# Token rows and operands moved by 320 bytes, and 256-column products that read their moving rows in turns from both token halves

## The chip, the core and the metric

The kernel runs on one core of a Trainium2 chip. TensorE (PE, the matrix engine) multiplies a moving operand by weights that it has loaded beforehand, and adds into one of eight PSUM banks of 512 fp32 columns. VectorE (DVE), ScalarE (ACT) and GpSimd (POOL) do the rest, and the SP queue issues all DMAs. The metric is the time of one execution in microseconds on the device; several executions were timed.

## The reference, cut to what matters

One transformer layer on x, 256 tokens of 512 features, in three steps, each added to x:

```
x = x + cross_attention(layernorm(x), ctx, ctx)   # 4096 context rows + the 256 tokens as keys and values
x = x + latent_attention(layernorm(x))            # 16 heads, low-rank q and kv, rope, causal
x = x + moe(layernorm(x))                         # 32 routed experts of width 256, top 8 with
                                                  # group limits, plus a shared one of width 512
```

The expert products are computed for every token, and the routing weight (zero for most experts) is applied to the result. The shared expert is treated as two more of width 256, so there are 34.

## The kernel before

**Precision.** Every fp32 operand is split into a rounded part (`_hi`, type fp32r) and the rest (`_lo`). A product is three matmuls: hi x hi, hi x lo, lo x hi, all added into the same PSUM columns. `product` (lines 443, 446, 447) and `added` (lines 451, 454, 455, for several open sums in one bank) issue them, so nearly all matmuls have these lines. Line 1014 is the matmul of the experts' gate and up products.

**Tiles.** SP loads weights and context into `raw`, two slots of 3072 columns, in the order of use. ScalarE rounds a loaded tile into `w_hi` (line 291), VectorE makes `w_lo` (line 296). The semaphores `hi_split`, `lo_split` and `used` pass the slots round; the splits run ahead of the matmuls that use them.

**Layout.** Token rows are kept transposed: 128 features on the partitions, 256 tokens along the free dimension. `xt_hi` and `xt_lo` hold the normed token rows, four chunks of 256 columns; `operands` is one long buffer in which all other split operands live by turns (queries `q_hi`, probabilities `pt_hi`, the hidden rows `h_hi` and so on). A chunk of 256 fp32 columns is 1024 bytes in each partition, a token half of 128 columns 512 bytes. `apart`, 56 unused columns ahead of `operands`, and the 16 columns ahead of `k_hi` and `v_hi` set where they start.

**The stages on the matrix engine**, in the order of time:

- `project_q` and `project_t`: queries and keys of the tokens from `xt_hi`, 48 matmuls of 256 columns each.
- `score_group`, eight times (the score stage, 21 to 67 us): context rows are the weights, the 256 query columns move; 48 matmuls each, by `added`. Then 24 more for the new keys, and `project_values` with 512 columns.
- `times_first`, `times_new`, `times_context`, `times_last` (the context stage, 76 to 125 us): context rows are the weights, 256 columns of probabilities move; 48 matmuls per context tile, by `product`, and two of 512 columns per tile by `add_up` (lines 599 and 600) for the softmax sums.
- Projections and latent attention (to 233 us), many small products.
- Experts: the first two by `expert_rows`, then for 32 experts `gate_up` (48 matmuls of 256 columns, line 1014: the weight columns are loaded, `xt_hi` or `xt_lo` moves) and `down` (12 of 512 columns by `product`: the hidden rows in `operands` are the weights, the tile of w moves).

The order of each engine's work is written out by hand. In the expert loop gate and up of one expert run on the matrix engine while ScalarE and VectorE work on the hidden rows of the expert before, and `down` of that one follows.

Of the kernel before, what the change touches and what calls it, by code (L numbers as in the profile page):

```python
# [35 lines left out]
P = 128  # L36
T = 256
D = 512
NC = D // P
# [73 lines left out]
def perceiver_layer(nc, x, small, wq, wk, wv, wo, ctx_t, ctx_n, w_qkv, w_rope, w_mla, w_exp, out):  # L113
    with ExitStack() as ctx:
        def sb(name, shape, dt=F32):
            return ctx.enter_context(nc.sbuf_tensor(name, shape, dt))
# [7 lines left out]
        w_hi = sb("w_hi", [P, 2, SLOT], F32R)  # L124
# [10 lines left out]
        top_row = sb("top_row", [P, 2])  # L135
        row_sum = sb("row_sum", [P, 2])
        weights = sb("weights", [P, 2, NE])
        xt_hi = sb("xt_hi", [P, NC, T], F32R)
        xt_lo = sb("xt_lo", [P, NC, T], F32R)
        rope_raw = sb("rope_raw", [P, 4, 512])[:, :, :]  # L140
# [297 lines left out]
        @block.tensor  # L438
        def _(pe):

            def product(o, a, b, start, stop, told=None):

                ins = pe.matmul(o, a[0], b[0], start=start, stop=False)  # L443
                if told is not None:
                    ins.then_inc(told, 1)
                pe.matmul(o, a[0], b[1], start=False, stop=False)  # L446
                return pe.matmul(o, a[1], b[0], start=False, stop=stop)  # L447

            def added(o, a, b, start, stop, told=None):

                ins = pe.matmul(o, a[0], b[0], start=start, stop=False, skip_group_check=True)  # L451
                if told is not None:
                    ins.then_inc(told, 1)
                pe.matmul(o, a[0], b[1], start=False, stop=False, skip_group_check=True)  # L454
                return pe.matmul(o, a[1], b[0], start=False, stop=stop, skip_group_check=True)  # L455
# [7 lines left out]
            def x_chunk(t, c, at=0, n=512):  # L463

                return wcols(t, OFF[c // 2] + (c % 2) * 512 + at, n)
# [12 lines left out]
            def project_t(t, first_bank, told=None, split=None):  # L478

                for m in range(NC):  # L480
                    b = first_bank + m // 2
                    for c in range(NC):
                        if m == 0 and c % 2 == 0:
                            ready(t, c // 2)
                            if split is not None:
                                pe.wait_ge(ev_lo, split + c // 2)
                        ins = product(bank[b][:, (m % 2) * T:(m % 2) * T + T], x_chunk(t, c, m * P, P),
                                      (xt_hi[:, c, :], xt_lo[:, c, :]), c == 0, c == NC - 1,
                                      told if m == c == 0 else None)
                        if m == NC - 1 and c == 1:  # L490
                            ins.then_inc(used[0], 1)
                    if m % 2:
                        ins.then_inc(bank_full[b], 1)
# [37 lines left out]
            def score_group(j, s):  # L531

                t = Tile(j, T_CT + s)
                for pair in range(2):
                    b = 2 * (s % 2) + pair
                    if not isinstance(j, int):
                        pe.wait_ge(s_copied, j * 4 + (2 * s + pair - 3))
                    for c in range(NC):
                        if pair == 0 and c % 2 == 0:
                            ready(t, c // 2)  # L540
                        for k in range(2):
                            ins = added(bank[b][:, k * T:k * T + T], x_chunk(t, c, (2 * pair + k) * P, P),
                                        (q_hi[:, c, :], q_lo[:, c, :]), c == k == 0, c == NC - 1,
                                        used[1] if pair == c == k == 0 else None)
                        if pair == 1 and c == 1:
                            ins.then_inc(used[0], 1)
                    ins.then_inc(bank_full[b], 1)
# [56 lines left out]
            def context_chunk(t, k, m):  # L604
                return x_chunk(t, k, m * P, P)

            def times_first():

                t = Tile(0, T_CN)
                for k in range(4):  # L610
                    pe.wait_ge(ev_lo, V_P0 + min(k, 2))
                    if k % 2 == 0:
                        ready(t, k // 2)
                    if k == 3:
                        pe.wait_ge(ones_rounded, 1)
                        add_up(pt_hi[:, 0, 2:4, :], pt_lo[:, 0, 2:4, :], first=True)
                    for m in range(NC):
                        ins = product(bank[out_banks[m]][:, 0:T], context_chunk(t, k, m),
                                      (pt_hi[:, 0, k, :], pt_lo[:, 0, k, :]), k == 0, False,
                                      used[1] if k == m == 0 else None)  # L620
                    if k == 1:
                        ins.then_inc(used[0], 1)
                ins.then_inc(used[1], 1)
# [10 lines left out]
            def times_context(j, s):  # L634

                t = Tile(j, T_CN + s)
                pe.wait_ge(ev_lo, j * 2 + (V_P1 + s - 1))
                add_up(pt_hi[:, s % 2, 2:4, :], pt_lo[:, s % 2, 2:4, :])
                for k in range(4):
                    if k % 2 == 0:  # L640
                        ready(t, k // 2)
                    for m in range(NC):
                        ins = product(bank[out_banks[m]][:, 0:T], context_chunk(t, k, m),
                                      (pt_hi[:, s % 2, k, :], pt_lo[:, s % 2, k, :]), False, False)
                    if k == 1:
                        ins.then_inc(used[0], 1)
                ins.then_inc(used[1], 1)
# [8 lines left out]
            def times_last():  # L656

                s = NG - 1
                t = Tile(0, T_CN + s)
                pe.wait_ge(ev_lo, V_P1 + s - 1)  # L660
                add_up(pt_hi[:, s % 2, 2:4, :], pt_lo[:, s % 2, 2:4, :], last=True)
                for m in range(NC):
                    if m == NC - 1:
                        transpose_totals()
                    for k in range(4):
                        if m == 0 and k % 2 == 0:
                            ready(t, k // 2)
                        ins = product(bank[out_banks[m]][:, 0:T], context_chunk(t, k, m),
                                      (pt_hi[:, s % 2, k, :], pt_lo[:, s % 2, k, :]), False, k == 3)
                        if m == NC - 1 and k == 1:  # L670
                            ins.then_inc(used[0], 1)
                    ins.then_inc(bank_full[out_banks[m]], 1)
# [333 lines left out]
            def gate_up(j, s, told=None):  # L1006

                t = Tile(j, T_E + s)
                b = 2 * (s % 2)

                def gate_or_up(u, m, c, a, x):
                    k = 0 if u == 0 or c == 0 else 2
                    at = (u * NC + c) * I if k == 0 else OFF[2] + (c - 1) * I
                    return pe.matmul(bank[b + u][:, m * T:m * T + T], a[:, t.slot, at + m * P:at + m * P + P],  # L1014
                                     x[:, c, :], start=c == 0 and a is w_hi and x is xt_hi,
                                     stop=c == NC - 1 and x is xt_lo)

                for m in range(2):
                    for c in range(NC):
                        if m == 0 and c < 2:  # L1020
                            ready(t, 2 * c)
                        products = ((w_hi, xt_hi), (w_lo, xt_hi), (w_hi, xt_lo))
                        if m == 1 and c == NC - 1:
                            for u in range(2):
                                for a, x in products:
                                    ins = gate_or_up(u, m, c, a, x)
                                    if u == 1 and a is w_lo:
                                        ins.then_inc(used[0], 1)
                                ins.then_inc(bank_full[b + u], 1)
                        else:  # L1030
                            for a, x in products:
                                ins = gate_or_up(0, m, c, a, x)
                                if told is not None:
                                    ins.then_inc(told, 1)
                                    told = None
                                gate_or_up(1, m, c, a, x)
# [910 lines left out]
```

## Time and profile before

| | |
|---|---|
| median of 3 runs | 523.87 us (522.31 to 525.99) |
| the profiled execution | 522.18 us |
| its span, first to last instruction | 520.4 us |
| matmuls, and busy share of PE | 3797, 98% |
| busy share of DVE, ACT, POOL | 77%, 58%, 6% |
| DMA | 86.25 MB, mean 166 GB/s |

A group of instructions is given by its line, its engine and its operation, then output and inputs by name, shapes, count, busy time and the mean of one. The duration of a matmul contains the passage through the array, and matmuls overlap, so the mean of one is longer than the time from one start to the next. PEld is the loading of weights, which overlaps the matmul before. The inputs of a matmul are named without a mark for the moving one; the shape (128x256) is that of the moving operand, 128*128 the part of the array that is used.

### The profile page before, as it was taken

The numbers are of one execution on the slowest core, as the hardware profiler recorded it, in microseconds if no ns is written. First come the engines' busy times: TensorE is split into PE (matmuls) and PEld (weight loads), VectorE is DVE, ScalarE is ACT, GpSimd is POOL, SyncE is SP. The second block draws the span as 40 slices with busy tenths as digits, with TensorE's granted clock in tenths as the row PEclk, the third lists the DMA queues.
The fourth block names the chain that finished last, engine by engine and source line by source line (L and its number), as shares of the span: only waits on it lengthen the run. The fifth ranks groups of instructions, "written<-read, shape, count | busy, mean of one in ns | idle before, by whom it ended". The sixth has DMA issues, their size and how long they took to land.

```text
span 520.4 us, 10258 instructions
## 1 busy us (share of the span) xinstructions
PE 509.5 (98%) x3797; PEld 473.3 (91%) x3797; DVE 402.3 (77%) x627; ACT 301.6 (58%) x437; POOL 29.5 (6%) x49
## 2 busy tenths in 40 slices
PE   9999999999999999989999999999999999999997
PEld 7999999999677998969899999999999999999997
DVE  6676668987888988877887778677776877778675
ACT  5646557774367676665564665646555465655631
POOL 1000000000624113001000000000000000000000
PEclk9999999999999999999999999999999999999999
DMA  8865453564412233334546564654646556564521
GB/s 283 302 198 200 167 163 89 195 207 131 151 37 77 77 105 137 128 116 154 202 132 201 170 225 157 215 189 173 215 160 229 172 191 204 165 229 155 214 71 40
DMA packets 19460, 86.25 MB, mean 166 GB/s; under 512 B 2160, under 2 KB 2416, under 8 KB 19312
## 3 DMA queue, kind: packets, MB, share of 16 engines
q1 hardware_dynamic: 19440, 85.99, 48.9%
q8 instruction: 12, 0.20, 0.2%
q14 instruction: 8, 0.07, 0.0%
HBM read 85.46 MB, written 0.52 MB: 165 GB/s over the span
## 4 chain that ended last, share of the span: by engine, by line
PE 83%; DVE 10%; ACT 3%; DMA 2%; issue 1%; POOL 0%; DVEq 0%; SPq 0%; ACTq 0%
PE bank L1014 32%; PE bank L443 12%; PE bank L447 11%; PE bank L446 11%; PE bank L451 4%; PE bank L454 4%; PE bank L455 4%; DVE w_lo L296 2%; DMA raw<-ctx_t_dram 2%; DVE operands L323 1%; ACT w_hi L291 1%; PE bank L792 1%; PE bank L812 1%; DVE score_rows L1412 1%; DVE operands L1417 1%
## 5 line engine op out<-in xcount | busy, mean ns | idle before, releaser
L291 ACT CAST w_hi<-raw 128x768 fp32r<-128x768 f32 (+3 forms) x158 | 159.5, 1040 | 98.3 <-PE bank L1014 82.6
L296 DVE TENSOR_TENSOR w_lo<-raw,w_hi 128x1280 fp32r<-128x1280 f32 (+3 forms) x156 | 182.9, 1210 | 16.4 <-ACT w_hi L291 15.3
L1014 PE MATMUL bank<-xt_hi,w_lo 128*128 128x256 f32 x512 | 105.4, 277 | 0.0
L1014 PE MATMUL bank<-xt_hi,w_hi 128*128 128x256 f32 x512 | 105.4, 277 | 0.0
L1014 PE MATMUL bank<-xt_lo,w_hi 128*128 128x256 f32 x512 | 105.2, 277 | 0.0
L1014 PEld LDWEIGHTS bank<-xt_hi,w_hi 128*128 128x128 f32 x512 | 81.8, 188 | 2.6
L1014 PEld LDWEIGHTS bank<-xt_lo,w_hi 128*128 128x128 f32 x512 | 79.8, 188 | 0.0
L1014 PEld LDWEIGHTS bank<-xt_hi,w_lo 128*128 128x128 f32 x512 | 79.7, 188 | 0.0
L443 PE MATMUL bank<-w_hi,operands 128*128 128x512 f32 (+1 forms) x194 | 75.1, 387 | 1.5 <-DVE operands L344 1.0
L447 PE MATMUL bank<-w_hi,operands 128*128 128x512 f32 (+1 forms) x194 | 74.1, 382 | 0.0
L446 PE MATMUL bank<-w_lo,operands 128*128 128x512 f32 (+1 forms) x194 | 73.8, 380 | 0.0
L1717 DVE SCALAR_TENSOR_TENSOR first_rows<-bank,weights,first_rows 128x512 f32<-128x512 f32 x66 | 49.2, 750 | 18.9 <-PE bank L447 17.8
L1729 DVE TENSOR_TENSOR operands<-score_rows,operands 128x512 fp32r<-128x512 f32 x32 | 22.2, 692 | 40.6 <-ACT operands L1312 40.6
L451 PE MATMUL bank<-operands,w_hi 128*128 128x256 f32 x160 | 45.8, 286 | 1.5 <-DVE w_lo L296 0.9
L454 PE MATMUL bank<-operands,w_hi 128*128 128x256 f32 x160 | 44.9, 280 | 0.0
L455 PE MATMUL bank<-operands,w_lo 128*128 128x256 f32 x160 | 44.8, 280 | 0.0
L443 PEld LDWEIGHTS bank<-w_hi,operands 128*128 128x128 f32 x194 | 36.5, 188 | 7.4 <-DVE operands L344 1.1
L447 PEld LDWEIGHTS bank<-w_hi,operands 128*128 128x128 f32 x194 | 36.5, 188 | 6.8
L446 PEld LDWEIGHTS bank<-w_lo,operands 128*128 128x128 f32 x194 | 36.5, 188 | 5.3
L319 ACT ACTIVATE operands<-bank 128x512 fp32r<-128x512 f32 (+1 forms) x59 | 32.2, 576 | 14.1 <-PE bank L447 8.1
L323 DVE TENSOR_TENSOR operands<-bank,operands 128x512 fp32r<-128x512 f32 (+1 forms) x59 | 36.9, 663 | 2.8 <-ACT operands L319 2.3
L1306 ACT ACTIVATE score_rows<-bank 128x512 f32<-128x512 f32 x32 | 19.2, 600 | 32.0 <-PE bank L1014 31.9
(202 smaller groups left out, 866.7 us busy)
## 6 DMA issues: line engine op xcount, KB each, us to landing
raw<-w_exp_dram SPq DMA_DIRECT2D x34, 896.0 KB, 4.7
raw<-w_exp_dram SPq DMA_DIRECT2D x34, 640.0 KB, 5.6
raw<-ctx_t_dram SPq DMA_DIRECT2D x16, 512.0 KB, 4.5
raw<-ctx_n_dram SPq DMA_DIRECT2D x16, 512.0 KB, 4.0
raw<-w_mla_dram SPq DMA_DIRECT2D x8, 512.0 KB, 3.6
raw<-w_mla_dram SPq DMA_DIRECT2D x8, 448.0 KB, 3.8
raw<-wq_dram SPq DMA_DIRECT2D x4, 256.0 KB, 5.1
raw<-wk_dram SPq DMA_DIRECT2D x2, 512.0 KB, 7.2
```

What stands on the lines that cost most here:

```text
L291: act.copy(w_hi[:, t.slot, at:at + n], raw[:, t.slot, at:at + n]).then_inc(hi_split[k], 1)
L296: eng.tensor_tensor(w_lo[:, t.slot, at:at + n], raw[:, t.slot, at:at + n], w_hi[:, t.slot, at:at + n].bitcast(F32), ALU.subtract) \
L319: act.activation(hi, bank[b][rows, at:at + n], ACT.Copy, scale=scale).then_inc(ev_hi, 1)
L323: dve.tensor_tensor(lo, bank[b][rows, at:at + n], hi.bitcast(F32), ALU.subtract) \
L443: ins = pe.matmul(o, a[0], b[0], start=start, stop=False)
L446: pe.matmul(o, a[0], b[1], start=False, stop=False)
L447: return pe.matmul(o, a[1], b[0], start=False, stop=stop)
L451: ins = pe.matmul(o, a[0], b[0], start=start, stop=False, skip_group_check=True)
L454: pe.matmul(o, a[0], b[1], start=False, stop=False, skip_group_check=True)
L455: return pe.matmul(o, a[1], b[0], start=False, stop=stop, skip_group_check=True)
L1014: return pe.matmul(bank[b + u][:, m * T:m * T + T], a[:, t.slot, at + m * P:at + m * P + P], x[:, c, :], start=c == 0 and a is w_hi and x ...
L1717: dve.scalar_tensor_tensor(out=res[:, h, :], in0=bank[b][:, :], scalar=w, in1=res[:, h, :], op0=ALU.mult, op1=ALU.add).then_inc(res_done, 1)
```

## The change

A buffer of 80 columns (320 bytes) is put ahead of `xt_hi`, so that it and all that is allocated behind it, `operands` too, lie 320 bytes further on. In most matmuls with 256 moving columns the moving operand and the output are given as three-dimensional patterns: 16 columns of the first token half, the same 16 of the second, then the next 16 of the first, and so on. Each product still reads the same elements and writes each to the same place. The products of `project_q`, of the new keys, of `times_new` and of the latent attention keep their plain pattern, and so do those with 512 columns and `expert_rows`.

```diff
         weights = sb("weights", [P, 2, NE])
+        apart_rows = sb("apart_rows", [P, 80])
         xt_hi = sb("xt_hi", [P, NC, T], F32R)
...
+            def turns(v):
+
+                return v.rearrange("p (a n i) -> p n a i", a=2, i=16)
+
...  project_t
-                        ins = product(bank[b][:, (m % 2) * T:(m % 2) * T + T], x_chunk(t, c, m * P, P),
-                                      (xt_hi[:, c, :], xt_lo[:, c, :]), c == 0, c == NC - 1,
+                        ins = product(turns(bank[b][:, (m % 2) * T:(m % 2) * T + T]), x_chunk(t, c, m * P, P),
+                                      (turns(xt_hi[:, c, :]), turns(xt_lo[:, c, :])), c == 0, c == NC - 1,
...  score_group
-                            ins = added(bank[b][:, k * T:k * T + T], x_chunk(t, c, (2 * pair + k) * P, P),
-                                        (q_hi[:, c, :], q_lo[:, c, :]), c == k == 0, c == NC - 1,
+                            ins = added(turns(bank[b][:, k * T:k * T + T]), x_chunk(t, c, (2 * pair + k) * P, P),
+                                        (turns(q_hi[:, c, :]), turns(q_lo[:, c, :])), c == k == 0, c == NC - 1,
...  times_context; times_first and times_last alike
-                        ins = product(bank[out_banks[m]][:, 0:T], context_chunk(t, k, m),
-                                      (pt_hi[:, s % 2, k, :], pt_lo[:, s % 2, k, :]), False, False)
+                        ins = product(turns(bank[out_banks[m]][:, 0:T]), context_chunk(t, k, m),
+                                      (turns(pt_hi[:, s % 2, k, :]), turns(pt_lo[:, s % 2, k, :])), False, False)
...  gate_up
-                    return pe.matmul(bank[b + u][:, m * T:m * T + T], a[:, t.slot, at + m * P:at + m * P + P],
-                                     x[:, c, :], start=c == 0 and a is w_hi and x is xt_hi,
+                    return pe.matmul(turns(bank[b + u][:, m * T:m * T + T]), a[:, t.slot, at + m * P:at + m * P + P],
+                                     turns(x[:, c, :]), start=c == 0 and a is w_hi and x is xt_hi,
```

## Rows read from the trace of the kernel before

**Rows 1.** The page: busy time, granted clock in tenths, and the chain by line.
```profile
PE 509.5 (98%) x3797; PEld 473.3 (91%) x3797; DVE 402.3 (77%) x627; ACT 301.6 (58%) x437; POOL 29.5 (6%) x49
...
PEclk9999999999999999999999999999999999999999
...
PE bank L1014 32%; PE bank L443 12%; PE bank L447 11%; PE bank L446 11%; PE bank L451 4%; PE bank L454 4%; PE bank L455 4%; DVE w_lo L296 2%; DMA raw<-ctx_t_dram 2%; DVE operands L323 1%; ACT w_hi L291 1%; PE bank L792 1%; PE bank L812 1%; DVE score_rows L1412 1%; DVE operands L1417 1%
```

**Rows 2.** Stretches: us, busy PE, PEld, DVE, ACT, POOL, clock, DMA share, GB/s.
```profile
21.00:67.00 46.00, 45.09 (x382) 44.76 (x382) 33.27 (x38) 26.50 (x36) 0.00 (x0) 1.00 0.58 191
76.00:125.00 49.00, 48.51 (x405) 47.42 (x405) 42.88 (x44) 33.61 (x38) 0.00 (x0) 1.00 0.51 156
268.56:276.77 8.21, 8.21 (x62) 7.72 (x62) 6.83 (x9) 5.42 (x6) 0.00 (x0) 1.00 0.74 251
```

**Rows 3.** The chain in order of time: start, us, what; one expert's piece.
```profile
293.20 5.47 PE bank L1014 x48
```

**Rows 4.** Groups by form, 36 to 60 us, then 303.3 to 306.0 us.
```profile
L451 PE MATMUL bank<-operands,w_hi 128*128 128x256 f32 x69 | 19.4, 281 | 0.0
...
L1014 PE MATMUL bank<-xt_hi,w_lo 128*128 128x256 f32 x8 | 1.6, 276 | 0.0
```

**Rows 5.** One stretch of the score stage, columns as in rows 2.
```profile
33.00:66.00 33.00, 33.00 (x282) 33.00 (x281) 21.93 (x24) 18.43 (x24) 0.00 (x0) 1.00 0.57 190
```

**Rows 6.** Timeline of PE in one expert: start, us, engine, line; x2 is two merged.
```profile
301.25 0.40 PE L1014 MATMUL bank<-xt_hi,w_hi 128*128 128x256 f32 x2
...
301.95 0.28 PE L1014 MATMUL bank<-xt_hi,w_hi 128*128 128x256 f32 x1
...
303.08 0.39 PE L1014 MATMUL bank<-xt_lo,w_hi 128*128 128x256 f32 x2
...
303.76 0.28 PE L1014 MATMUL bank<-xt_lo,w_hi 128*128 128x256 f32 x1
```

**Rows 7.** Groups by form over the span, the 256-column products.
```profile
L1014 PE MATMUL bank<-xt_hi,w_lo 128*128 128x256 f32 x512 | 105.4, 277 | 0.0
...
L451 PE MATMUL bank<-operands,w_hi 128*128 128x256 f32 x160 | 45.8, 286 | 1.5 <-DVE w_lo L296 0.9 <-DVE operands L344 0.6
...
L443 PE MATMUL bank<-operands,w_hi 128*128 128x256 f32 x128 | 35.6, 278 | 0.0
...
L443 PE MATMUL bank<-xt_hi,w_hi 128*128 128x256 f32 x32 | 9.1, 284 | 0.0
```

**Rows 8.** Timeline of PE, products of 128 columns in the latent attention.
```profile
190.76 0.28 PE L446 MATMUL bank<-operands 128*128 128x128 f32 x1
190.87 0.27 PE L447 MATMUL bank<-operands 128*128 128x128 f32 x1
```

**Rows 9.** Timeline of PE, first and tenth of the down products of one expert.
```profile
298.73 0.39 PE L446 MATMUL bank<-w_lo,operands 128*128 128x512 f32 x1
...
300.79 0.39 PE L446 MATMUL bank<-w_lo,operands 128*128 128x512 f32 x1
```

**Rows 10.** Groups by form, 299.3 to 300.9 us (down), then 101 to 106 us (sums).
```profile
L447 PE MATMUL bank<-w_hi,operands 128*128 128x512 f32 x3 | 1.2, 394 | 0.0
...
L443 PE MATMUL bank<-w_hi,operands 128*128 128x512 f32 x3 | 1.2, 389 | 0.0
...
L599 PE MATMUL bank<-operands,shares 128*128 128x512 f32 x1 | 0.4, 402 | 0.0
L600 PE MATMUL bank<-operands,shares 128*128 128x512 f32 x1 | 0.4, 399 | 0.0
```

**Rows 11.** Groups in 187.56 to 187.60 us, then in 264.85 to 264.90 us.
```profile
L447 PE MATMUL bank<-w_hi,operands 128*128 128x512 f32 x1 | 0.4, 397 | 0.0
...
L1014 PE MATMUL bank<-xt_lo,w_hi 128*128 128x256 f32 x1 | 0.3, 277 | 0.0
```

**Rows 12.** Timeline of PEld: the next weight loads after those two products.
```profile
187.62 0.42 PEld L792 LDWEIGHTS bank<-operands 64*128 64x128 f32 x6 [0.36 <-DVE operands L323]
...
265.52 0.19 PEld L443 LDWEIGHTS bank<-w_hi,operands 128*128 128x128 f32 x1 [0.77 <-DVE first_rows L1717]
```

More of the change, by code:

```diff
@@ L617, in times_first @@
                     for m in range(NC):
-                        ins = product(bank[out_banks[m]][:, 0:T], context_chunk(t, k, m),
-                                      (pt_hi[:, 0, k, :], pt_lo[:, 0, k, :]), k == 0, False,
+                        ins = product(turns(bank[out_banks[m]][:, 0:T]), context_chunk(t, k, m),
+                                      (turns(pt_hi[:, 0, k, :]), turns(pt_lo[:, 0, k, :])), k == 0, False,
                                       used[1] if k == m == 0 else None)
@@ L642, in times_context @@
                     for m in range(NC):
-                        ins = product(bank[out_banks[m]][:, 0:T], context_chunk(t, k, m),
-                                      (pt_hi[:, s % 2, k, :], pt_lo[:, s % 2, k, :]), False, False)
+                        ins = product(turns(bank[out_banks[m]][:, 0:T]), context_chunk(t, k, m),
+                                      (turns(pt_hi[:, s % 2, k, :]), turns(pt_lo[:, s % 2, k, :])), False, False)
                     if k == 1:
@@ L667, in times_last @@
                             ready(t, k // 2)
-                        ins = product(bank[out_banks[m]][:, 0:T], context_chunk(t, k, m),
-                                      (pt_hi[:, s % 2, k, :], pt_lo[:, s % 2, k, :]), False, k == 3)
+                        ins = product(turns(bank[out_banks[m]][:, 0:T]), context_chunk(t, k, m),
+                                      (turns(pt_hi[:, s % 2, k, :]), turns(pt_lo[:, s % 2, k, :])), False, k == 3)
                         if m == NC - 1 and k == 1:
```

## The prediction

> **What bounds the kernel now.** I read the page first. The matrix engine is busy 98% of the 520.4 us span, the clock row shows nines throughout, and line 1014 alone holds 32% of the chain that ended last [rows 1]. The stage windows say the same of each stage: the other engines have room, the matrix engine has none. VectorE is busy 33.3 of 46 us in the score stage, 42.9 of 49 in the context stage and 6.8 of 8.2 in one expert; the DMA engines' share is 0.74 at most [rows 2]. So time changes here by what one matmul costs, times how many there are.
>
> How long is one? "Mean ns of one" is no spacing, because matmuls overlap. The chain gives it: 48 gate and up products take 5.47 us, 113.96 ns each [rows 3]. At the 2.4 GHz level 256 columns are 256/2.4 = 106.7 ns, so about 7 ns are lost per product, nearly 16 columns' time. The loss comes in two sizes. In the middle of an expert a product shows 276 ns, in the score stage 281 [rows 4]. Their spacings differ as much: 33.00 us of the score stage touch 282 products, 2.4 of which are overlap at the edge, so 33,000/279.6 = 118.0 ns [rows 5]; inside an expert six products start in 0.68 us, 113.3 ns, while the first six after the 512-column ones take 0.70 [rows 6]. I take 113.3 for the fast pace and, by the 281 ns, 117.7 for the slow one. A stream settles into one or the other, and both are above 106.7.
>
> **What the change removes, adds and moves.** No instruction, wait or DMA is added or taken; only addresses and the order of columns change. From the allocation order in the code, with sizes rounded up to 32 bytes, the weight tile now lies 64 bytes after the moving rows modulo 512, in every rewritten product. The change makes this 256. In turns of 16 columns, with the halves 512 bytes apart, the moving read goes 64 bytes forward (modulo 512) in the time in which it went 128; that is the pace of the next product's weight read, 128 columns in the time of 256. If the loss is one meeting of these two reads per product (a loss of one 64-byte piece, 6.7 ns, would fit), they now run in step, half a cycle apart, and never meet. That is my mechanism; it is inferred, no row shows a bank.
>
> Products rewritten: 512 x 3 = 1536 in gate and up, 128 x 3 = 384 in the context stage, 384 of the 160 x 3 on lines 451 to 455, and 48 of the 32 x 3 with token rows and w [rows 7]. Together 2352.
>
> What spacing is left? The bound from below is 106.7 ns. From above, no reason excludes a loss, so that bound is a rival's. The nearest row is one where the moving read is short and the weight load sets the pace: products of 128 columns with weights of the same 128 columns start 0.11 us apart [rows 8]. I take 110 ns, for the weight load stays the same and a product can't follow its predecessor faster than its weights.
>
> Gate and up: (113.96 - 110) x 1536 = 6.1 us. Score: (117.7 - 110) x 384 = 3.0 us. Context: its first group shows 278 ns [rows 7], 1 to 2 above the 276 of the fast pace, so (114 - 110) x 384 = 1.5 us. Keys: (117.7 - 110) x 48 = 0.4 us. Sum 11.0 us. With all loss gone (106.7 ns) it would be 11.2 + 4.2 + 2.8 + 0.5 = 18.7 us.
>
> What is late next: VectorE's 42.9 of 49 us in the context stage would become 42.9 of 47.5, 90%, so there a split of the next tile can come late; I give back 0.5 us. In an expert VectorE has 6.83 of about 8.0 us, which I cost at nothing, as tiles are split ahead of their use; without that cover one expert could not go below the 6.83.
>
> The 512-column products of the down projection stay as written, but their weights (the hidden rows, in the operands) move by 320 bytes, from 64 before the moving tile to 256 after. There are about 400 of them, now 229 ns apart (nine from 298.73 to 300.79 us) [rows 9]. The row with another distance is the pair on lines 599 and 600, with 402 and 399 ns against 389 to 394: some 10 ns more [rows 10], but its weights start off the 64-byte grid too. So between -1.2 us (400 x 3 ns, all at the fastest of the three) and +4 us (400 x 10). I take 0: both distances are on the grid. The other moved operands, in the projections and the latent attention, get the same small unknown, at 0.
>
> Sum: 11.0 - 0.5 = 10.5 us. Against the profiled execution, 522.18 us: 511.7. The median of the runs shown, 523.87, is 1.7 above that execution, and their spread is 3.7; I predict 512.5.
>
> **Rivals.**
>
> *Nothing changes.* The strongest evidence against me is a product that runs with no weight load beside it. A 512-column one shows 397 ns, no less than the 389 to 394 of those that have one; a 256-column one shows the fast pace's 277 [rows 11]. The loads that follow them start only after 0.36 and 0.77 us without any [rows 12]. If the moving read loses its 7 ns by itself, the new order finds the same loss: 522 to 524 us. The Trainium skill ("SBUF — State Buffer", Who interferes with whom) says that the matrix engine has two independent read ports, for moving rows and for weights, and waits on nobody; by that rule the weight read costs the moving read nothing and the time stays. The trace agrees in these two products. For me speaks that the loss has two levels in streams of the same shape, so something between the streams is in step or not. Chance 0.22.
>
> *Broken runs cost time (slower).* Each product now reads and writes 16 runs of 64 bytes where it had one. In this trace every output is unbroken, so no row prices a break. If a break costs one column's time (0.417 ns, about what is lost now per 16 columns), a product gets 16 x 0.417 = 6.7 ns longer, 2352 of them 15.7 us: 538 us. It decides from 10.5 us/(2352 x 16) = 0.28 ns per break on. The Trainium skill ("PSUM — Partial Sum Buffer", Specifications) warns that any non-contiguous access pattern there slows matmuls significantly; by it the change loses. No run so far shows it. Runs of 16 columns are long, which speaks against it. Chance 0.17.
>
> *The slow pace everywhere (slower).* If reads in step lock into the slow pace, gate and up go from 113.96 to 117.7 (5.7 us) and context from 114 to 117.7 (1.4 us): 529 us. Chance 0.11.
>
> **How the numbers follow.** My forecast has 0.50. About 1% either way is what a measurement of this kernel can tell from no change. Faster 0.50; same 0.22; slower 0.17 + 0.11 = 0.28. The range goes down to 506: removal of the whole loss (503.5) is unlikely with the weight load's pace in the way. Upward it takes in no change and the slow pace, to 531; outside lie the broken runs and a little below, 0.2 in all. My case alone: 506 to 516.
>
> **What would show it.** Right: 48 products of line 1014 in about 5.3 us instead of 5.47, score rows at about 273 ns instead of 281, an expert at 8.0 us. Wrong: 276 and 281 ns again (nothing changes); 283 ns or more on line 1014 (broken runs); 281 there (the slow pace). If the down projection's rows move from 389 to 394 ns, the shift of 320 bytes matters by itself. It would also be wrong if VectorE or a late split appears ahead of the matmuls in the chain.

## The result, and the profile after

The changed kernel takes **534.33 us** (median of 10 runs, 533.73 to 535.08), the kernel before 521.48 (10 runs beside them, 519.45 to 527.44). The ratio is 1.0242, interval 1.0212 to 1.0273: slower by 2.4%. The ratio is that of the mean times without the longest execution of the kernel before (527.44 us), which counts as a slow one. The profiled execution took 533.52 us with a span of 531.7 us, 11.3 us more than the span before. The forecast was 512.5, and the range ended at 531.

The page after, the lines that answer to [rows 1] (line 1014 is now 1019; lines 443, 446, 447 are 448, 451, 452; lines 451, 454, 455 are 456, 459, 460):

```profile
PE 522.6 (98%) x3797; PEld 486.2 (91%) x3797; DVE 402.5 (76%) x627; ACT 301.7 (57%) x437; POOL 29.5 (6%) x49
...
PEclk9999999999999999999999999999999999999999
...
PE bank L1019 35%; PE bank L448 13%; PE bank L452 12%; PE bank L451 12%; PE bank L456 4%; PE bank L459 4%; PE bank L460 4%; DVE w_lo L297 1%; PE bank L502 1%; PE bank L797 1%; DVE operands L324 1%; PE bank L817 1%; DVE score_rows L1417 1%; DVE operands L1422 1%; PE bank L778 1%
```

The same engine bounds the kernel, with the same number of matmuls and the same granted clock, and its busy time has grown by 13.1 us. VectorE's busy time has not moved (402.3 before). So the products themselves have become dearer, and most of all those of the experts, whose line has gone from 32% of the chain to 35%.

The chain in order of time after, one expert's piece (start, us, what), answers to [rows 3], and the group of that line over the span answers to [rows 7]:

```profile
304.55 5.76 PE bank L1019 x48
```

```profile
L1019 PE MATMUL bank<-xt_lo,w_hi 128*128 128x256 f32 x512 | 108.1, 282 | 0.0
```

48 products take 5.76 us instead of 5.47: 120.0 ns each instead of 114.0. In the group the mean of one, the time from its start to its modelled end, is 282 ns where it was 277.

Stretches of the span after, columns as in [rows 2]; they answer to [rows 2] and [rows 5]:

```profile
21.00:67.00 46.00, 45.92 (x383) 45.71 (x382) 32.43 (x37) 26.31 (x35) 0.00 (x0) 1.00 0.58 190
76.00:125.00 49.00, 48.91 (x392) 47.92 (x391) 41.52 (x42) 33.01 (x36) 0.00 (x0) 1.00 0.52 153
```

```profile
33.00:66.00 33.00, 33.00 (x277) 33.00 (x276) 21.89 (x24) 18.12 (x24) 0.00 (x0) 1.00 0.55 184
```

In the middle of the score stage 277 products are touched instead of 282: 33,000/(277 - 2.4) = 120.2 ns, where it was 118.0. From here on I give **spacings**: the mean distance from the start of one matmul to the start of the next over a stage, worked out from all start times of the trace, stalls left out. For the experts after it is 120.0 ns, as the chain has it. The stages then account for the difference in span (us, from start to start, before and after):

| stage | before | after | difference |
|---|---|---|---|
| gate and up, 1536 products | 175.94 | 184.80 | +8.85 |
| context, 384 | 44.63 | 46.41 | +1.78 |
| score, 384 | 46.47 | 46.43 | -0.04 |
| down (512 columns) | 92.41 | 92.93 | +0.52 |
| the two expert_rows, 96 | 12.00 | 12.18 | +0.18 |
| project_q and project_t, 96 | 11.38 | 11.59 | +0.21 |
| all else | 133.59 | 133.42 | -0.17 |

The score stage shows how a slower product can cost nothing. Its spacing rose from 117.4 to 120.0 ns, 1.0 us over 384 products, but the stage before had a wait in it. The waits of PE between 21 and 67 us before, the only row (after, there is none):

```profile
PE bank L451 <- DVE w_lo L296: 0.9, 1, 0.9
```

In [rows 2] the matrix engine was busy for 45.09 of those 46 us; now it is for 45.92. The wait was filled by the slower products.

### The profile page after: what moved, and what is told of

Read it like the earlier page. It is cut to its first block, busy times and chain, and to the rows that moved or that the text cites. A ratio compares the mean times of both kernels' runs of the same rounds, so it can differ in the third digit from the quotient of the medians.

```text
span 531.7 us, 10258 instructions
## 1 busy us (share of the span) xinstructions
PE 522.6 (98%) x3797; PEld 486.2 (91%) x3797; DVE 402.5 (76%) x627; ACT 301.7 (57%) x437; POOL 29.5 (6%) x49
## 4 chain that ended last, share of the span: by engine, by line
PE 90%; DVE 6%; ACT 2%; issue 1%; POOL 0%; ACTq 0%; DVEq 0%; POOLq 0%
PE bank L1019 35%; PE bank L448 13%; PE bank L452 12%; PE bank L451 12%; PE bank L456 4%; PE bank L459 4%; PE bank L460 4%; DVE w_lo L297 1%; PE bank L502 1%; PE bank L797 1%; DVE operands L324 1%; PE bank L817 1%; DVE score_rows L1417 1%; DVE operands L1422 1%; PE bank L778 1%
## 5 line engine op out<-in xcount | busy, mean ns | idle before, releaser
L1019 PE MATMUL bank<-xt_hi,w_hi 128*128 128x256 f32 x512 | 108.7, 284 | 0.0
L1019 PE MATMUL bank<-xt_lo,w_hi 128*128 128x256 f32 x512 | 108.1, 282 | 0.0
L1019 PE MATMUL bank<-xt_hi,w_lo 128*128 128x256 f32 x512 | 108.0, 282 | 0.0
L1019 PEld LDWEIGHTS bank<-xt_hi,w_hi 128*128 128x128 f32 x512 | 83.1, 189 | 2.5
L1019 PEld LDWEIGHTS bank<-xt_hi,w_lo 128*128 128x128 f32 x512 | 81.8, 189 | 0.0
L1019 PEld LDWEIGHTS bank<-xt_lo,w_hi 128*128 128x128 f32 x512 | 81.3, 190 | 0.0
```

The lines of the kernel that those rows point to most:

```text
L1019: return pe.matmul(turns(bank[b + u][:, m * T:m * T + T]), a[:, t.slot, at + m * P:at + m * P + P], turns(x[:, c, :]), start=c == 0 and a ...
```

## Experiments

A word on the figures: "distance" is, as in the prediction, how far behind the moving rows the next product's weight columns start, modulo 512 bytes (64 before, 256 after). Where an expectation speaks of eight even and eight odd experts, there are sixteen of each among the 32; its spacings are not touched by that. "Plain order" reads the 256 moving columns one after the other, "in turns" reads them by turns from both halves. The edits are cut to what differs. From part 2 on each run is one execution, so its total is set beside no interval and the argument goes by the spacings in its trace.

**1. The two halves of the change, each alone.** The move alone is one line:

```diff
+        apart_rows = sb("apart_rows", [P, 80])
```

> The kernel before with the 80 columns ahead of the token rows alone; every product keeps its plain pattern. Theory A (the distance of 256 bytes between weights and moving rows costs, in whatever order the rows are read): about 534 us like the changed kernel, ratio 1.02 to 1.03, gate and up at 282 ns for one (120 ns apart). Rival B (the broken runs cost): 521 to 523 us, ratio within 1%, gate and up at 276 to 277 ns. Rival C (only both together cost): as B here and as B in the run with the turns alone.

The turns alone are all other lines of the change, at the addresses of before.

> The changed kernel without the 80 columns: the rewritten products read in turns, and every address is that of the kernel before (weights 64 bytes after the moving rows modulo 512). Theory A (the distance costs): 521 to 523 us, ratio within 1%, gate and up at 276 to 277 ns. Rival B (the broken runs cost, 16 of them one column each): about 534 to 537 us, ratio 1.02 to 1.03, gate and up at 282 ns or more. If the read in step with the weights at 64 bytes keeps meeting them, the products get slower still than 282 ns.

The move alone: 533.14 us, ratio 1.0181 (1.0088 to 1.0274). The turns alone: 532.68 us, ratio 1.0173 (1.008 to 1.0266). The chain in order of time with the move alone, then with the turns alone:

```profile
304.52 5.75 PE bank L1015 x48
```

```profile
304.17 5.76 PE bank L1018 x48
```

Each half by itself does nearly all of it: 119.8 ns per product with the move alone, 120.0 with the turns alone, 120.0 with both. In the context stage it is 119.7, 120.0 and 120.0. They don't add. With the move alone the products of `times_new`, whose rows and weights lie in the same buffer and so keep the distance of 64, take 117.8 ns beside 119.7 of the other context products, whose rows stand alike and whose distance is 256. In the changed kernel, where `times_new` is still in plain order, it takes 114.2. So in plain order it is the place of the weights relative to the rows that matters, by some 2 to 6 ns.

**2. Is it the length of the reads?** If the weight load sets the pace, a shorter one helps; if the moving read does, fewer moving columns do. First 96 weight columns in gate and up, then 224 moving ones, both at the addresses of before in plain order:

```diff
-  bank[b + u][:, m * T:m * T + T], a[:, t.slot, at + m * P:at + m * P + P]
+  bank[b + u][0:96, m * T:m * T + T], a[:, t.slot, at + m * P:at + m * P + 96]
```

> The kernel before, gate and up products with 96 instead of 128 weight columns (their last 32 output rows are left uncomputed). Theory L (the pace of a product is that of the next weight load, which the moving read delays): the load gets a quarter shorter, so products come 107 to 109 ns apart instead of 113.3, one expert about 0.25 us shorter, some 514 us in all. Rival M (the moving read loses the time by itself): 113 to 118 ns apart as before, 521 to 524 us.

```diff
-  bank[b + u][:, m * T:m * T + T], ... x[:, c, :]
+  bank[b + u][:, m * T:m * T + 224], ... x[:, c, 0:224]
```

> The kernel before, gate and up products with 224 instead of 256 moving columns (the last 32 tokens are left uncomputed). Theory L (the weight load sets the pace): 110 to 113 ns apart, hardly less than 113.3, since the load stays at 128 columns; 517 to 522 us. Rival M (the moving read sets the pace, 0.44 ns a column): 99 to 103 ns apart if the load allowed it, at any rate down to the 109 or 110 of the products with 128 columns, 514 to 517 us.

526.48 and 517.8 us. The chain in order of time with 96 weight columns, then with 224 moving ones:

```profile
301.03 5.63 PE bank L1014 x48
```

```profile
299.19 5.35 PE bank L1014 x48
```

With a shorter load the product is not faster but slower, 117.2 ns: at 256 moving columns the load's length does not set the pace. With 224 moving columns, 93.3 ns at 2.4 GHz, it takes 111.5, close to the 0.11 us that products with a load of 128 columns take [rows 8]; there the load is probably the bound, though no run has 224 columns with a shorter load. If it is, a product of 256 columns would have ended near the 110 ns that I took even with no loss at all.

**3. Reading in turns or writing in turns?** The two sides of the turned pattern, one in the even experts, the other in the odd:

```diff
+  turns(bank[...]) if s % 2 else bank[...]
+  x[:, c, :] if s % 2 else turns(x[:, c, :])
```

> Addresses as before. In the experts' gate and up products the eight experts with odd s write their result in turns of 16 columns and read the moving rows in plain order; the eight with even s read the moving rows in turns and write in plain order (so their tokens come out permuted: that part of the output is left wrong). One product of 256 columns took 113.3 ns in this stage before and 120.0 ns with both in turns. Theory R (the order of the moving read takes the products out of the 113.3 ns pace): even experts 120.0, odd experts 113.3 ns, the stage near 180 us. Theory P (the broken runs of the accumulated write cost it): even experts 113.3, odd experts 120.0. If each alone does it, 120.0 in both and the stage near 184.5 us. Whole kernel in the first two cases 523 to 528 us, in the third about 532 less what the other stages keep, near 527.

525.12 us. The chain, an odd expert (writes in turns) and then an even one (reads in turns):

```profile
292.16 5.46 PE bank L1018 x48
300.37 5.76 PE bank L1018 x48
```

It is the read alone: 113.7 ns with the output in turns, 120.0 with the rows in turns. Accumulating into 16 runs of 16 columns costs nothing here.

**4. Other distances, with plain order in the even experts and turns in the odd.** Only the widths of the two empty buffers differ, by which token rows and operands move:

```diff
+        apart_rows = sb("apart_rows", [P, 16])
-        apart = sb("apart", [P, 56])
+        apart = sb("apart", [P, 152])
```

> The token rows are moved so that weight columns and moving rows stand 0 bytes apart, and the operands so that theirs stand 128 bytes apart (both modulo 512; before 64, after the change 256). In the expert loop the eight odd experts read and write in turns, the eight even ones in plain order; all other stages in plain order. Theory O (120.0 ns is what the moving read takes for itself, and only plain order at a distance near 64 falls into the quicker pace): even and odd experts 120.0 ns, score and context 120.0 ns, kernel 531 to 534 us. Theory D (every distance and order has a price of its own): some of the four groups differ from 120.0 by over 2 ns, and one may lie below 113.3.

> As the run with 0 and 128, with the token rows at a distance of 192 bytes and the operands at 320. Theory O: 120.0 ns in even and odd experts, score and context, kernel 531 to 534 us. Theory D: groups differ by over 2 ns; if the price grows with the distance from 64, 192 would be cheaper than 256 (under 120.0) and 320 about as dear.

> As the run with 0 and 128, with the token rows at a distance of 384 bytes and the operands at 448. The down products, 512 columns at 448, took 229.2 ns before, 9 ns over twice 110. Theory O: 120.0 ns in the experts at 384; at 448, 117.8 or 113.3 if that distance is like 64 from the other side, otherwise 120.0. Theory D: groups differ by over 2 ns in some other order.

533.63, 527.15 and 532.18 us. The chain at distance 192, plain and then in turns, and the middle of its score stage, at distance 320 (columns as in [rows 2]):

```profile
299.83 5.65 PE bank L1019 x48
308.24 5.76 PE bank L1019 x48
```

```profile
33.00:66.00 33.00, 33.00 (x294) 33.00 (x293) 22.22 (x25) 18.81 (x25) 0.00 (x0) 1.00 0.62 201
```

294 products instead of 277 in the same 33 us: 113.2 ns. Spacings of all runs in plain order (ns; gate and up, or the score stage), the distance taken modulo 256:

| distance | ns | distance | ns |
|---|---|---|---|
| 0 | 119.7 (0), 119.8 (256) | 96 | 118.7 |
| 32 | 118.3 | 128 | 118.7 (128), 118.6 (384) |
| 48 | 119.0 | 160 | 120.0 |
| 56 | 120.0 | 192 | 117.8 (192), 113.3 or 117.8 (448) |
| 64 | 113.3 to 114.0 or 117.8 (64 and 320) | 224 | 116.9 |
| 72, 80 | 120.0, 119.2 | | |

The 113.3 at 448 comes from a stage that the edits leave alone. In `expert_rows` the roles are swapped: the token rows are the weights and the tile moves, so at the addresses of before the distance is 448. One unbroken stretch of it in the trace of before, then in the run of part 3, each time a product and the one 57 products later (start, us, engine, line):

```profile
238.55 0.28 PE L447 MATMUL bank<-w_hi,xt_lo 128*128 128x256 f32 x1
...
245.26 0.28 PE L447 MATMUL bank<-w_hi,xt_lo 128*128 128x256 f32 x1
```

```profile
237.12 0.28 PE L451 MATMUL bank<-w_hi,xt_lo 128*128 128x256 f32 x1
...
243.58 0.28 PE L451 MATMUL bank<-w_hi,xt_lo 128*128 128x256 f32 x1
```

57 spacings in 6.71 us are 117.7 ns, in 6.46 us 113.3. So 192 has the same two paces as 64.

In turns of 16 columns it is 120.0, 119.9 and 120.0 ns at 0, 192 and 384, as at 64 and 256. So plain order has a price that hangs on the distance modulo 256 bytes, and turns have one that does not hang on it at all. The kernel before stood at a distance where plain order can be cheap. The change went to one of the dearest. That it is the distance, and not where the moving rows lie, `times_new` shows: its distance is 64 in every run, and wherever it was moved by a multiple of 32 bytes it took 113.3 to 114.3 ns or 117.8.

**5. The grid around 64.** Two more runs filled in 32, 96, 160 and 224, and two went close to 64, by slices that start some columns later.

> Token rows at a distance of 96 bytes, operands at 32. Even experts in plain order, odd ones in turns of 64 columns, all else in plain order. Theory P4 (the price hangs on the distance modulo 256 bytes): 96 and 32 lie between 64 (113.3) and 128 (118.7) and between 0 (119.8) and 64; if the price goes straight between them, 116.0 ns in experts, keys and expert rows, and 116.6 in score and context; in steps of 64 bytes, one of the neighbours' prices. Odd experts like the even ones within 1 ns. Theory B: odd experts 1.3 ns above the even ones. A distance that takes less than 113 ns would be the way to a faster kernel.

> Token rows at a distance of 224 bytes, operands at 160. Even experts in plain order, odd ones in turns of 64 columns, all else in plain order. Theory P4: between 192 (117.8) and 256 (119.8), and between 128 (118.7) and 192: 118.8 ns in experts, 118.2 in score and context. Odd experts like the even ones within 1 ns; by theory B 1.3 ns above them.

```diff
-  operands = sb("operands", [P, 11776], F32R)
+  operands = sb("operands", [P, 11776 + 58], F32R)[:, 58:]
```

> Plain order everywhere. Token rows at a distance of 48 bytes, operands at 56 (modulo 256), so 16 and 8 bytes from the 64 of the kernel before. Measured so far: 32 gave 118.3, 64 gave 113.3 or 117.8, 96 gave 118.7. Theory G (64-byte grid: only an odd multiple of 64 can settle in 113.3): 118 to 119 ns in experts and score at once. Theory H (the loss has a minimum near 64, possibly not at it): one of 48 and 56 takes 114 ns or less; under 113.0 would give a faster kernel than before, under 519 us.

> As the run with 48 and 56, with token rows at 80 and operands at 72 (modulo 256). Theory G: 118 to 119 ns in both. Theory H: one of them at 114 ns or less, under 113.0 for a faster kernel.

532.76, 531.55, 533.19 and 533.34 us; the spacings stand in the table. Nothing takes less than 113.3. The straight lines that I drew between neighbours missed: 96 was to take 116.0 ns and took 118.7, 224 was to take 118.8 and took 116.9, 160 was to take 118.2 and took 120.0. Nor is the price a slope with its low point near 64: 8 bytes to either side it is 120.0. The theory of a grid of 64 bytes is the nearer one, though it gave 118 to 119. In the two runs close to 64 the products of `times_new` took 119.9 and 120.3 ns at a distance of 64, with both rows and weights 8 bytes off the grid; in the two runs before, 32 bytes off it, they took 114.3 and 117.8. So where the rows start matters as well as the distance, 8 bytes but not 32.

**6. How wide a turn?** Turns of 32 columns in the even experts, of 64 in the odd ones, at the addresses of before (`turns` with the width as its second argument, for output and rows):

```diff
+  turns(x[:, c, :], 64) if s % 2 else turns(x[:, c, :], 32)
```

> Addresses as before. Gate and up in turns of 32 columns in the even experts and of 64 columns (256 bytes) in the odd ones; everything else in plain order. The runs with moved addresses gave the same prices at distances that differ by 256 bytes (0 and 256: 119.7 and 119.8 ns; 64 and 320: 113.3 and 113.9; 128 and 384: 118.7 and 118.6; 192 and 448: 117.8 and 117.7). Theory P4 (what counts is the place modulo 256 bytes that is read at each time): turns of 64 columns run through the same places as plain order, the halves being 512 bytes apart, and take 113.3 ns like it (or 117.8, its other pace); turns of 32 do not and take another price, near 120. Theory B (every leap of the moving read costs): 16-column turns lost 6.7 ns in 15 leaps, so turns of 32 lose 3.1 (116.4 ns), turns of 64 lose 1.3 (114.7 ns).

524.29 us. The chain, an odd expert and then an even one:

```profile
292.19 5.46 PE bank L1018 x48
300.40 5.70 PE bank L1018 x48
```

Turns of 64 columns take 113.7 ns, those of 32 take 118.7. In the two runs of part 5 the odd experts had turns of 64 as well: 118.8 beside 118.7 in plain order at 96, and 116.9 beside 116.9 at 224. A turn of 64 columns is 256 bytes, and the halves are 512 apart, so modulo 256 it reads the same places in the same order as plain order does; it also has the same price, at 64, 96 and 224.

**7. Does the weight read take part at all?** 32 weight columns instead of 128 in gate and up, with plain order in the even experts and turns of 16 in the odd ones, at distance 64 and then at 256:

```diff
-  a[:, t.slot, at + m * P:at + m * P + P]
+  a[:, t.slot, at + m * P:at + m * P + 32]
```

> Addresses as before. The gate and up products load 32 weight columns instead of 128, so that the weight read is a quarter as long (the last 96 output rows of each are left uncomputed). Even experts in plain order, odd ones in turns of 16 columns. Theory O (the moving read takes 120.0 ns by itself, and the weight read beside it only lets it fall into a quicker pace): even experts between 113 and 120 ns, odd experts 120.0. Theory M (the loss comes from meeting the weight read, so it shrinks with the read): even experts 108 to 109.5 ns, odd ones 108 to 111. Kernel 523 to 526 us by O, 513 to 516 by M.

> Moved rows and operands of the change (distance 256), plain order except in the odd experts, which use turns of 16 columns; gate and up load 32 weight columns instead of 128 (the last 96 output rows of each are left uncomputed). At distance 64 the same cut left the paces as they were: 113.8 ns in plain order, 120.0 in turns. Theory S (only where and when the next weight read begins counts, or the moving read alone, never how long the weight read is): 119.8 ns in the plain experts and 120.0 in the turned ones. Theory M256 (at a distance of 256 the reads do meet, for the whole length of the weight read, which they don't at 64): the plain experts fall to a quarter of the loss over 113.3, some 115 ns.

526.17 and 531.05 us. The chain at 64, plain and then in turns, with the weight load's group (its mean of one is 188 ns with 128 columns), and the chain at 256, plain and then in turns:

```profile
301.54 5.46 PE bank L1018 x48
309.74 5.76 PE bank L1018 x48
```

```profile
L1018 PEld LDWEIGHTS bank<-xt_lo,w_hi 128*32 128x32 f32 x512 | 56.2, 110 | 3.7
```

```profile
304.29 5.66 PE bank L1019 x48
312.69 5.76 PE bank L1019 x48
```

The load is 78 ns shorter, and the products in turns take 120.0 ns as before, at both distances. In plain order nothing is gained at 64 (113.8); at 256 it is 117.8 instead of 119.8, between the two theories. So the price of turns comes from the moving read alone, as far as length and place of the weight read can tell; in plain order at 256 the weight read has a part in it, a small one.

**8. What in the order costs?** The last two runs read the 16 pieces of 16 columns in other orders, at the addresses of before. In the first, the odd experts leap before every piece and yet run straight through the places modulo 256; the even ones read no place twice in succession (the numbers are the step from pair to pair and the leap inside a pair, in columns):

```diff
+  leaps(x, c, 32, 144) if s % 2 else leaps(x, c, 16, 160)
```

> Addresses as before, output in plain order. The moving rows of gate and up are read in 16 pieces of 16 columns (64 bytes) with a leap before each. Odd experts: alternately 144 columns on and 112 back, so that the pieces' places modulo 256 bytes run 0, 64, 128, 192, 0 and so on, as in plain order. Even experts: alternately 160 on and 144 back, places 0, 128, 64, 192, 128, 0, 192, 64 and so on, no place twice in succession. (Part of the columns read are other tokens', so these products are other numbers.) Theory P4 (what counts is the row of places modulo 256): odd experts 113.3 to 113.8 ns in spite of 15 leaps; even experts over 117. Theory L16 (a leap every 16 columns costs, only rarer ones are free): both 120.0. Theory R2 (the cost of turns of 16 is that each place is read twice in succession): both clearly under 120.0, the even ones under 117.

The second reads and writes with a constant step of 256 bytes (even) or 128 (odd):

```diff
+                return v.rearrange("p (n a i) -> p a n i", a=k, i=16)
...
+  strided(x[:, c, :], 2) if s % 2 else strided(x[:, c, :], 4)
```

> Addresses as before. Moving rows and output of gate and up go in pieces of 16 columns with a constant step: in the even experts 256 bytes (places modulo 256 the same four times, then the next), in the odd ones 128 bytes (places 0, 128, 0, 128 through one pass, then 64, 192). Theory R2: even experts, with 12 repeats of a place instead of 8, above 120.0, odd ones, with none, under 117. Theory P4: both at 117 to 120.0 or above, since neither row of places is that of plain order. Theory L16: 120.0 in both.

529.29 and 532.99 us. The chain of the first, an odd and then an even expert, and of the second, an even and then an odd one:

```profile
325.70 5.66 PE bank L1020 x48
334.12 5.92 PE bank L1020 x48
```

```profile
303.59 5.75 PE bank L1018 x48
312.10 5.82 PE bank L1018 x48
```

A constant step of 256 bytes takes 119.8 ns, one of 128 bytes 121.2. The straight row with a leap every 16 columns takes 117.8 ns, the row without repeats 123.2. That the repeats cost is refuted: no repeats took 123.2 and 121.2, twelve repeats 119.8. That the leaps by themselves set the price is refuted too: 15 leaps are in the 117.8 as in the 123.2. What I expected of the straight row was 113.3 to 113.8, and that missed. 117.8 is the other pace of plain order at this distance, but all sixteen odd experts took it, while the sixteen that read in plain order at these addresses in part 3 took 113.7 to 113.9; whether the leaps cost those 4 ns is not shown. A row of places that is not straight modulo 256 has taken 118.7 to 123.2 in every run.

**The two paces of plain order at 64 are both met with the same code.** The middle of the score stage in these last two runs, which both leave it as it was before (columns as in [rows 2]), first of `leaps`, then of the constant steps:

```profile
33.00:66.00 33.00, 33.00 (x294) 33.00 (x293) 22.14 (x26) 18.81 (x26) 0.00 (x0) 1.00 0.61 201
```

```profile
33.00:66.00 33.00, 33.00 (x283) 33.00 (x282) 21.53 (x24) 18.42 (x24) 0.00 (x0) 1.00 0.59 189
```

33,000/291.6 = 113.2 ns and 33,000/280.6 = 117.6. The trace of before has both paces on one line: the first expert, between its first and last line here 38 spacings, and the second, 20 spacings (timeline of PE, x2 is two merged):

```profile
251.10 0.40 PE L1014 MATMUL bank<-xt_hi,w_lo 128*128 128x256 f32 x2
...
255.58 0.40 PE L1014 MATMUL bank<-xt_lo,w_hi 128*128 128x256 f32 x2
...
259.57 0.40 PE L1014 MATMUL bank<-xt_hi,w_lo 128*128 128x256 f32 x2
...
261.84 0.39 PE L1014 MATMUL bank<-xt_lo,w_hi 128*128 128x256 f32 x2
```

4.48 us are 117.9 ns each, 2.27 us 113.5, and the other thirty experts run like the second. In the kept traces either pace is held for as long as a stream of products is unbroken, and changes only over a break, by other products or a wait: in the score stage of before, the products that start from 22.08 to 25.96 us came 114 ns apart, and those behind the wait of 0.9 us 117.8. What decides at a break, no run here tells.

The kernel before spreads over 8 us in 10 runs, the changed one, whose rewritten products have but one pace, over 1.4. The two paces would explain that only in part by what is shown: the score stage's 4.4 ns x 384 are 1.7 us, and the rest would need most experts in the slow pace, which no kept trace at these addresses in plain order has. No version was found that beats the kernel before.

## Why the prediction was wrong

**What bounds the kernel** was right: the time is the products times their spacing, and all of the 11.3 us is in that.

**The two paces**, 113.3 and 117.7, were read rightly. That they belong to stages was not: I priced the score stage's slow pace as its own, and the same stage in the same code ran at 113.4 in five of the eight traces that leave it as it was.

**The step that failed** is the mechanism: "If the loss is one meeting of these two reads per product [...] they now run in step, half a cycle apart, and never meet." The runs showed in its place a price of the moving read's order. Turns of 16 columns take 120.0 ns at distances of 0, 64, 192, 256 and 384, with weights of 128 columns and of 32. Nothing in that price moved with the place of the weights, and turns give up the 113.3 that plain order has at 64. Of the terms, gate and up were to give 6.1 us and cost 8.85; context was to give 1.5 and cost 1.78; the score stage was to give 3.0 and gave nothing; the keys were to give 0.4 and cost 0.1. The floor of 110 ns is not contradicted (111.5 with 224 columns), but no product of 256 columns came near it.

**The second half of the same step**, the move to 256, I had not priced apart from the turns. By itself it is as bad: 0 modulo 256 is among the dearest distances for plain order.

**What stays as written but moves**, at 0: the bounds for the down products were -1.2 to +4 us, and it was +0.52. The timeline of PE after, first and tenth of one expert's down products, answers to [rows 9]:

```profile
301.62 0.40 PE L448 MATMUL bank<-w_hi,operands 128*128 128x512 f32 x1
...
303.70 0.39 PE L448 MATMUL bank<-w_hi,operands 128*128 128x512 f32 x1
```

Nine spacings in 2.08 us, 231 ns, against 2.06 before. The two `expert_rows` and `project_q`, only moved, went from 117.3 and 117.8 to 119.7 and 119.9 ns, 0.3 us together.

**What is late next** did not come up. A wait that I had not looked at did: the 0.9 us of the score stage, which took up the loss there.

**The rivals.** *Nothing changes* had an observation that the runs bear out for turns, that the moving read loses its time by itself [rows 11], and drew the wrong end from it: "the new order finds the same loss". It found twice the loss, 13.3 ns over 106.7 instead of 6.7. The rule that the matrix engine has two independent read ports and waits on nobody (the Trainium skill, "SBUF — State Buffer", Who interferes with whom) agrees with the turns here, 120.0 ns at every place and length of the weight read. In plain order the measurement differs from it: 113.7 to 119.8 ns by the place of the next weights, and 2.0 ns less at 256 when the load is a quarter as long.

*Broken runs cost time* has the sign, and over the fast pace the 6.7 ns per product that it priced. That the size agrees is luck, for the number of breaks is not what sets the cost. Three breaks of the read cost nothing in turns of 64 columns, and 15 leaps gave 117.8 in one order and 123.2 in another. Writing in 16 runs took 113.7 ns against 113.3 to 114.0 unbroken. The sentence that any non-contiguous pattern there slows matmuls significantly (the Trainium skill, "PSUM — Partial Sum Buffer", Specifications) is not borne out for runs of 16 fp32 columns.

*The slow pace everywhere* came nearest. It is one pace everywhere, but 120.0 ns and not 117.7, a level that no row of before shows for a whole stage. With 120.0 in its place the same sum gives (120.0 - 113.96) x 1536 = 9.3 us and (120.0 - 114) x 384 = 2.3 us, 11.6 together, close to what came. The bound that I put on the rows, 283 ns for broken runs and 281 for the slow pace, fell between: they show 282 to 284.

## What to carry to other kernels

A loss of a few per cent in every product says that something repeats, not what it is; before an address or an order is changed for it, cut one suspect by itself (here three quarters of the weight columns, which left the spacing where it was, 113.8 and 120.0 ns). Where the kernel stands at an address that happens to be good, a move can only be judged by runs at several distances: of 12 distances modulo 256 tried here, two, 64 and 192, gave 113.3 ns, and each of them 117.8 as well. Change address and order in separate runs, since either alone brought the products to 120 ns and together they look like one cause.

## What the runs showed that I had not expected

- A product of 256 fp32r columns takes from 113.3 to 120.0 ns in plain order at the same granted clock of 1.00, where 256/2.4 is 106.7. The distance between the moving rows and the next weights modulo 256 bytes decides, with two paces, 113.3 and 117.8, at 64 and 192; so does a start of both 8 bytes off, which took 119.9 and 120.3 at a distance of 64.
- Turns of 64 columns in the read, which keep the row of places modulo 256 bytes, are free (113.7 ns beside 113.7 to 114.0 in plain order); turns that don't keep it cost 5 to 6.3 ns at a distance of 64 (32 columns: 118.7; 16 columns: 120.0). Why, no run shows.
- Turns of 16 columns in the output of accumulating matmuls cost nothing (113.7 ns).
- A weight load of 96 columns instead of 128 came with slower products (117.2 ns instead of 114.0, near the slow pace of 117.8), one of 32 did not (113.8). Each is one execution, and this stays open.
